# A selective-scan stage on one core: rows of C by DMA, and states written over their decays in PSUM

## What was changed

Rows of C travel with those of B: all 32 rows are stored to DRAM, and one transfer for two units loads a row of B and a row of C, both broadcast, into a tile [128, 2, 512] of a ring of 8. Its slot is taken again when `weigh` is done with it on DVE, not when POOL is. The spreading on PE, the selector and the three bf16 parts are gone, with their semaphores. The two banks of C join those of the decays: there are four (ND), the scan writes its states over its decays in place (`state(u)`), and the ring `h` in SBUF is gone. ACT writes the decay of unit u when `weigh` of unit u-4 is done with the bank; if that unit's segment is even, it first copies the unit's last column out of the bank to `carry`, one column for each unit. `weigh` reads states from PSUM and the row of C from SBUF, and waits for PE's sum of unit u-8 by a semaphore that now counts every sum. POOL waits for the constants before its first memset. The diff, cut to its core (renamings such as `% 2` to `% NF` left out):

```diff
-    RD, RH, RW, RB = 8, 4, 8, 8
+    RD, RW, RB = 8, 8, 8
-    h = sh.take("p (r s) -> p r s", RH * BANK, r=RH)
-    b_sb = sh.take("p (r s) -> p r s", RB * BANK, r=RB)
+    bc_sb = sh.take("p (r k s) -> p r k s", RB * 2 * BANK, r=RB, k=2)
-    Y, C_BANK, DECAY, FRONT = 0, 2, 4, 6
+    Y, DECAY, FRONT = 0, 2, 6
+    NF, ND = 2, 4
+    def state(u):
+        return ps[:, DECAY + u % ND, :]
...
-        def load_b(v):
+        def load_rows(v):
             f, n = v // (UNITS // 2), v % NS
             if v >= RB:
-                eng.wait_ge(drive_ready, 2 * (v - RB) + 2)
-            eng.wait_ge(b_stored, 16 * (f + 1))
-            eng.dma_start(b_sb[:, v % RB, :], b_rows[f % 2, n:n + 1, :].broadcast_to([P, BANK])).then_inc(b_in[v % RB], 16)
+                eng.wait_ge(weighted, 2 * (v - RB) + 2)
+            eng.wait_ge(bc_stored, 16 * (f + 1))
+            rows = bc_rows[f % 2].rearrange("(k n) s -> n k s", k=2)[n:n + 1]
+            eng.dma_start(bc_sb[:, v % RB], rows.broadcast_to([P, 2, BANK])).then_inc(bc_in[v % RB], 16)
...
     def pool(eng):
+        eng.wait_ge(*sh.constants)
-        eng.memset(sel, 0.0).then_inc(sel_ready, 1)
-        for part in range(3):
-            eng.wait_ge(sel_ready, part + 2)
-            eng.affine_select(out=sel, in_=sel, ...)
-        rest_of_rows(0)
-        low_of_rows(0)
...
     def scalar(eng):
-        high_rows(0)
-        mid_rows(0)
-        low_rows(0)
...
-            if u >= 2:
-                eng.wait_ge(scanned, u - 1)
-            eng.activation(ps[:, DECAY + u % 2, :], dt[:, g % 2, m, :], ACT.Exp,
+            if u >= ND:
+                eng.wait_ge(weighted, u - ND + 1)
+                before, m0, n0 = of_unit(u - ND)
+                if before % 2 == 0:
+                    eng.activation(carry[:, n0, m0:m0 + 1], state(u)[:, BANK - 1:BANK], ACT.Copy).then_inc(carried, 1)
+                    eng.wait_ge(carried, before // 2 * UNITS + (u - ND) % UNITS + 1)
+            eng.activation(ps[:, DECAY + u % ND, :], dt[:, g % 2, m, :], ACT.Exp,
                            scale=a_neg[:, g // 4 % 2, m, n:n + 1]).then_inc(decay_ready, 1)
-            if p % 2 and u >= 3:                   # the copy of two last columns, L640 to L646
...
         def weigh(u):
-            eng.wait_ge(c_spread, u // 2 + 1)
             eng.wait_ge(scanned, u + 1)
-            eng.tensor_tensor(hc[:, u % RW, :], h[:, u % RH, :], ps[:, C_BANK + u // 2 % 2, :], ALU.mult).then_inc(weighted, 1)
+            if u >= RW:
+                eng.wait_ge(added_up, u - RW + 1)
+            eng.tensor_tensor(hc[:, u % RW, :], state(u), bc_sb[:, u // 2 % RB, 1, :], ALU.mult).then_inc(weighted, 1)
...
-            eng.tensor_tensor_scan(h[:, u % RH, :], ps[:, DECAY + u % 2, :], drive[:, u % RD, :], first,
+            eng.tensor_tensor_scan(state(u), state(u), drive[:, u % RD, :], first,
                                    ALU.mult, ALU.add).then_inc(scanned, 1)
...
     def tensor(eng):
-        eng.wait_ge(sel_ready, 5)
-        spread(0)
-        spread(1)
-            mm = eng.matmul(ps[:, Y + u % 2, :], sh.ident, hc[:, u % RW, :], start=False, stop=n == NS - 1)
-            if p % 2 and u // 2 + 2 < SEGS * (UNITS // 2):
-                spread(u // 2 + 2)
+            eng.matmul(ps[:, Y + u % 2, :], sh.ident, hc[:, u % RW, :], start=False, stop=n == NS - 1).then_inc(added_up, 1)
```

More of the change, by code:

```diff
@@ L304, in mamba @@
     front_done = sh.sem("mb_front_done")
-    taken = [sh.sem(f"mb_taken{r}") for r in range(2)]
+    taken = [sh.sem(f"mb_taken{r}") for r in range(NF)]
     head_ready, u_copied, tapped, conv = (sh.sem("mb_" + k) for k in ("head_ready", "u_copied", "tapped", "conv"))
     uc_ready, z_ready = sh.sem("mb_uc_ready"), sh.sem("mb_z_ready")
-    hi_ready, rest_ready, mid_ready = sh.sem("mb_hi"), sh.sem("mb_rest"), sh.sem("mb_mid")
-    low_ready, parts_ready = sh.sem("mb_low"), sh.sem("mb_parts")
     exped, logged, soft = sh.sem("mb_exped"), sh.sem("mb_logged"), sh.sem("mb_soft")
     dtu_ready = sh.sem("mb_dtu_ready")
-    b_stored = sh.sem("mb_b_stored")
-    b_in = [sh.sem(f"mb_b_in{r}") for r in range(RB)]
-    c_spread = sh.sem("mb_c_spread")
+    bc_stored = sh.sem("mb_bc_stored")
+    bc_in = [sh.sem(f"mb_bc_in{r}") for r in range(RB)]
     decay_ready, drive_ready = sh.sem("mb_decay"), sh.sem("mb_drive")
-    scanned, weighted, summed = sh.sem("mb_scanned"), sh.sem("mb_weighted"), sh.sem("mb_summed")
+    scanned, weighted, added_up = sh.sem("mb_scanned"), sh.sem("mb_weighted"), sh.sem("mb_added_up")
     gated, carried, x_done = sh.sem("mb_gated"), sh.sem("mb_carried"), sh.sem("mb_x_done")
@@ L471, in pool @@
             v = u // 2
-            eng.wait_ge(b_in[v % RB], 16 * (v // RB + 1))
-            eng.tensor_tensor(drive[:, u % RD, :], dtu[:, g % 2, m, :], b_sb[:, v % RB, :], ALU.mult)\
+            eng.wait_ge(bc_in[v % RB], 16 * (v // RB + 1))
+            eng.tensor_tensor(drive[:, u % RD, :], dtu[:, g % 2, m, :], bc_sb[:, v % RB, 0, :], ALU.mult)\
                 .then_inc(drive_ready, 1)
@@ L553, in rows_of_x @@
             if f:
[L554 to L571, removed]
+                eng.wait_ge(bc_stored, 16 * f)
+            eng.activation(dt_low[0:R, :], ps[0:R, FRONT + k % NF, :], ACT.Copy)
+            eng.activation(bc[0:32, :], ps[R:R + 32, FRONT + k % NF, :], ACT.Copy).then_inc(taken[k % NF], 1)
         def step(f, m):
@@ L576, in step @@
             eng.activation(dt[:, f % 2, m, :], bank(k), ACT.Relu, bias=dtb[:, m:m + 1])
-            eng.activation(ey[:, m, :], bank(k), ACT.Abs, bias=dtb[:, m:m + 1]).then_inc(taken[k % 2], 1)
+            eng.activation(ey[:, m, :], bank(k), ACT.Abs, bias=dtb[:, m:m + 1]).then_inc(taken[k % NF], 1)
         def exponential(f, m):
@@ L587, in copy_z @@
             eng.wait_ge(front_done, k + 1)
-            eng.activation(sz[:, f % 2, m, :], bank(k), ACT.Copy).then_inc(taken[k % 2], 1)
+            eng.activation(sz[:, f % 2, m, :], bank(k), ACT.Copy).then_inc(taken[k % NF], 1)
         def gate_z(f):
@@ L716, in convolve @@
                 else:
-                    ins_.then_inc(taken[k % 2], 1)
+                    ins_.then_inc(taken[k % NF], 1)
         def gate(g, half, q):
             m = 2 * half + q
-            eng.wait_ge(summed, g * M + m + 1)
+            eng.wait_ge(added_up, g * UNITS + (half + 1) * HALF - 1 + q)
             eng.wait_ge(z_ready, g + 1)
@@ L781, in vector @@
             add_out(SEGS - 1, o)
-        eng.wait_ge(taken[use_out(SEGS - 1, 0) % 2], use_out(SEGS - 1, 0) // 2 + 1)
-        eng.wait_ge(taken[use_out(SEGS - 1, 1) % 2], use_out(SEGS - 1, 1) // 2 + 1)
+        for o in range(2):
+            wait_taken(eng, use_out(SEGS - 1, o))
         eng.memset(rem[:, 0:1], 0.0).then_inc(x_done, 1)
@@ L833, in out_projection @@
             mm.then_inc(front_done, 1)
-        def spread(v):
-            g, n = v // (UNITS // 2), v % NS
-            eng.wait_ge(parts_ready, g + 1)
-            eng.matmul(ps[:, C_BANK + v % 2, :], sel[0:96, n, :], parts[0:96, g % 2, :], start=True, stop=True)\
-                .then_inc(c_spread, 1)
         def skip_path(g, half, q):
```

80 lines of the change are left out of this document (22 added, 58 removed).

## The computation

```
u, z  = split(layer_norm(x) @ in_w)                # 512 + 512 columns
u     = silu(causal_conv4(u) + conv_b)
dbl   = u @ xproj_w                                # 64 columns for dt, 16 for B, 16 for C
dt    = softplus(dbl[:, :64] @ dtproj_w + dtproj_b)
A     = -exp(A_log)                                # [512, 16]
h_t   = exp(dt_t * A) * h_{t-1} + (dt_t * u_t) B_t # a state for every channel and every n of 16
y_t   = sum over n of h_t[:, n] * C_t[n]  + u_t * D
x     = x + (y * silu(z)) @ out_w
```

## Baseline

| | |
|---|---|
| executions | 4876.42, 4878.37, 4889.35 us; median 4878.37 |
| profiled execution | 4889.27 us; its span, first to last instruction, 4887.6 us |
| busy in the span | PE 82%, DVE 68%, POOL 46%, ACT 41% |
| recurrent stage | first scan at 83.24 us, last residual add begins at 2146.79 us |

### One profiled run, no edit

The page is one execution under the profiler, slowest core; times in us unless marked ns, Lnnn a source line. Parts: engine busy times, 40 slices in busy tenths (PEclk is TensorE's granted clock), DMA queues, the critical chain, the costliest instruction groups (busy, mean ns, idle before and its releaser), DMA issues. The chain is left out here.

```text
span 4887.6 us, 50670 instructions
## 1 busy us (share of the span) xinstructions
PE 4027.9 (82%) x16032; PEld 2220.7 (45%) x16032; DVE 3347.8 (68%) x5467; ACT 1997.2 (41%) x3277; POOL 2261.5 (46%) x1890
## 2 busy tenths in 40 slices
PE   5888888888888888849747887999968999967898
PEld 1233333333333333324422325888833444656898
DVE  4999999999999999984576654444445555054433
ACT  4666666666566666522223442111121444322100
POOL 6888888888888888920020111444330111000320
PEclk8999999999999999989977887999987999988899
DMA  2122221222222222210024311000042221000000
GB/s 79 60 66 79 65 71 62 67 79 71 66 67 76 65 71 67 70 48 3 1 89 48 47 19 44 27 26 27 1 109 83 44 52 24 9 15 0 26 18 31
DMA packets 223222, 240.90 MB, mean 49 GB/s; under 512 B 100481, under 2 KB 131516, under 8 KB 222716
## 3 DMA queue, kind: packets, MB, share of 16 engines
q1 hardware_dynamic: 222972, 237.82, 18.0%
HBM read 209.58 MB, written 25.69 MB: 48 GB/s over the span
## 5 line engine op out<-in xcount | busy, mean ns | idle before, releaser
L473 POOL TENSOR_TENSOR arena<-arena 128x512 f32<-128x512 f32 x1024 | 1279.7, 1271 | 289.3 <-DVE arena L760 282.2
L760 DVE TENSOR_TENSOR_SCAN arena<-psum,arena 128x512 f32<-128x512 f32 x1024 | 1271.4, 1242 | 91.1 <-POOL arena L473 50.7
L865 PE MATMUL psum<-arena,base 128*128 128x512 f32 x2048 | 1108.4, 641 | 270.0 <-DVE arena L735 264.4
L638 ACT ACTIVATE psum<-arena 128x512 f32<-128x512 f32 x1024 | 704.5, 689 | 772.9 <-DVE arena L760 769.6
L865 PEld LDWEIGHTS psum<-arena,base 128*128 128x128 f32 x2048 | 355.6, 196 | 909.2 <-DVE arena L735 752.2
L224 POOL TENSOR_TENSOR rounded<-arena,rounded 128x512 fp32r<-128x512 f32 (+2 forms) x181 | 315.3, 1748 | 803.0 <-DVE rounded L220 803.0
L735 DVE TENSOR_TENSOR arena<-arena,psum 128x512 f32<-128x512 f32 x1024 | 673.6, 658 | 0.0
L230 PE MATMUL psum<-rounded 128*128 128x256 f32 (+1 forms) x1728 | 561.4, 325 | 37.4 <-DVE arena L1650 17.9
L231 PE MATMUL psum<-rounded 128*128 128x256 f32 (+1 forms) x1728 | 560.8, 325 | 2.3 <-issue 2.3
L232 PE MATMUL psum<-rounded 128*128 128x256 f32 (+1 forms) x1728 | 559.9, 324 | 0.0
L1119 DVE TENSOR_REDUCE arena<-psum 128x1 f32<-128x512 f32 (+3 forms) x768 | 402.6, 554 | 194.7 <-PE psum L1182 133.3
(11 more groups left out here) (283 smaller groups left out, 5365.4 us busy)
## 6 DMA issues: line engine op xcount, KB each, us to landing
arena<-mb_b_rows SPq DMA_DIRECT2D x512, 256.0 KB, 3.1
arena<-L_ffn_w SPq DMA_DIRECT2D x34, 512.0 KB, 4.3
arena<-f_parts SPq DMA_DIRECT2D x96, 128.0 KB, 7.0
arena<-l_parts SPq DMA_DIRECT2D x96, 128.0 KB, 6.2
l_v<-arena SPq DMA_DIRECT2D x16, 512.0 KB, 3.5
arena<-l_v SPq DMA_DIRECT2D x32, 256.0 KB, 4.3
f_parts<-arena SPq DMA_DIRECT2D x24, 256.0 KB, 2.4
l_parts<-arena SPq DMA_DIRECT2D x24, 256.0 KB, 2.3
```

The source lines that it names most:

```text
L473: eng.tensor_tensor(drive[:, u % RD, :], dtu[:, g % 2, m, :], b_sb[:, v % RB, :], ALU.mult)\
L638: eng.activation(ps[:, DECAY + u % 2, :], dt[:, g % 2, m, :], ACT.Exp, scale=a_neg[:, g // 4 % 2, m, n:n + 1]).then_inc(decay_ready, 1)
L760: eng.tensor_tensor_scan(h[:, u % RH, :], ps[:, DECAY + u % 2, :], drive[:, u % RD, :], first, ALU.mult, ALU.add).then_inc(scanned, 1)
L865: mm = eng.matmul(ps[:, Y + u % 2, :], sh.ident, hc[:, u % RW, :], start=False, stop=n == NS - 1)
```

## Expected

DVE was taken to bound the loop, each unit costing its two instructions. Prologue -9.7, ACT's lateness -24 and the scan's output +2 sum to -31.7 us, from 4878.4 to 4847 us; range 4818 to 4888.

## Timing with the edit

Change in run time: -0.66%.

The kernel after took 4848.03 us (median of 5 executions, 4841.03 to 4855.19), the kernel before beside it 4878.37 (5 executions, 4872.52 to 4889.35): a ratio of 0.9934, 95% interval 0.9915 to 0.9953: a small gain, but clear of the scatter. The forecast was 4847. The profiled execution of after took 4843.81 us around a span of 4842.1.

The account below looks back on a forecast made before the run.

Parts of the forecast that it names:

- Prologue: Before the loop: POOL's softplus of segment 0 starts without waiting for all ACT's exponentials, so the first scan comes 9.7 us earlier.
- ACT's lateness: In the loop: ACT may begin decays 1.2 us earlier, so DVE's lateness falls from 42.0 to 17.7 us, gain 24.
- the covered ends: At each DVE wait for ACT: a scan's last 0.08 us overlap the next instruction, added to the listed idle.
- The ring's lead: ACT's decays: released by `weigh` of u-4, 0.07 us behind scan u-2's start, instead of at that scan's end; 1.2 us earlier.
- the 0.1 allowed in each even segment: At p = 44 to 51, where ACT has copy, decay and softplus: 0.1 us lateness per even segment, eight segments.
- The scan's output: DVE's scan writing PSUM instead of SBUF: 2 ns more a scan, 2 us over 1024 scans.
- The nearest row (L712): DVE instruction whose PSUM and SBUF writes took 750 and 748 ns, taken as the price of the scan's PSUM write.
- Rival A: Between scan and product: the end of a scan into PSUM isn't covered, up to 82 us, 4929 us; chance 0.17.
- Rival C: The scan gets shorter, as ACT's PSUM writes do: 17 to 30 ns give 4830 to 4816 us; chance 0.08.
- The product: DVE's multiplication of states by the row of C: no change in cost, no idle ahead of it; 0 us.
- Roles exchanged: 0: DVE's multiplication by the row of C: one SBUF and one PSUM operand before and after, so no cost.
- DMA and what left PE and POOL: Doubled transfer bytes stay hidden by 11 us of cover; spreads off PE and subtractions off POOL gain nothing; 0 us.

Follow-up runs that it names:

- the run with the old order: The changed kernel, but POOL's softplus of segment 0 again begins only after the last of ACT's four logarithms; 4861.0 us in one execution.
- half the traffic: The changed kernel loading only the row of B, which the product reads too, C left out of the computation; 4852.39 us in one execution.
- the kernel with silu moved: The changed kernel with silu of z moved from p = 60 to p = 28 of the next segment, beside silu of u; 4839.05 us, ratio 0.9910.

## Afterwards

### Why the prediction was right

*Prologue, forecast -9.7, measured -8.9.* The mechanism is the one told; the run with the old order gives 7.9 to 8.3 us back. ACT's first exponential came at 42.73 us instead of 41.92, 0.8 later than in the earlier trace rows, and this moved softplus with it. The forecast took the time of a step ahead of the change as fixed; in the nine traces of kernels whose code up to there is after's, it ranges from 41.69 to 43.29, so the 0.8 lies within scatter.

*ACT's lateness, forecast from 42.0 to 17.7, measured 45.9 to 16.2* (14.9 + 16 x 0.08, the covered ends added as in the forecast; 45.9 is the forecast's 42.0 and 3.9 that it missed). The ring's lead is the one told. Term by term: even segments 1.32 for 1.38, odd 0.73 for 0.76, segment 0 at p = 33 0.53 for 0.53, and nothing for the 0.1 allowed in each even segment at p = 44 to 51. With three banks that stretch does cost 0.15 to 0.19 us a unit, so the loss is there, and four banks hide it. The forecast had the lateness of before too small. The 0.19 us that it put at p = 49 is scan 48's, and beside it, at p = 47 and 49 to 52 of every even segment, 40 distances from product to scan lie at 0.62 to 0.75 us where 0.58 is usual, 3.9 us in sum. The trace lists no wait there, but in all 40 the scan starts 0.03 us behind the end of its decay, so this is ACT's lateness as well, as here in the kernel before, 0.74 us from product to scan:

```profile
446.48 0.66 DVE L735 TENSOR_TENSOR arena<-arena,psum 128x512 f32<-128x512 f32 x1
446.51 0.67 ACT L638 ACTIVATE psum<-arena 128x512 f32<-128x512 f32 x1
...
447.22 1.22 DVE L760 TENSOR_TENSOR_SCAN arena<-psum,arena 128x512 f32<-128x512 f32 x1
```

With four banks they are gone. Copies that split the rows of C stood in this stretch before; how much of the 3.9 us was theirs is not shown.

*The scan's output, forecast +2, measured -6.* The nearest row (L712) gave the size, a few ns, but not the sign. Rival A, the uncovered end, would have shown 1.24 us from scan to product instead of 1.157: it is out. Rival C has its sign and a third of its size. The Trainium skill's table in "VectorE: DVE Perf Modes" (section on the TRN2 errata) gives a PSUM source 62 cycles more than an SBUF source; charged likewise to this write, an estimate from the table is 65 ns more a scan. The table says nothing of a write, and this write shows no such price: the distance from scan to product fell by 6 ns.

*The product, forecast 0, measured +11 ns, 11 us.* This is the term that failed. "Roles exchanged: 0" took two kinds of placement as one because each has an operand in either memory. The runs show instead that the placement costs: with the states in PSUM the next instruction begins 11 ns later, and half the traffic and the other order of operands leave that unchanged; why is open. It nearly cancels the 6 us of the scan and the 3.9 us of small gaps, neither of which was forecast: that is luck.

*A term that no step named, -3.7 us:* the small two-SBUF-input instruction, whose wait is the rest of a POOL instruction, took 0.43 us on average instead of 0.68 to the next scan, since it falls at another place in POOL's stream. In before, in the segment whose line of after is shown above:

```profile
358.60 0.53 DVE L701 SCALAR_TENSOR_TENSOR arena<-arena 128x4 f32<-128x4 f32 x1
```

It was luck of phase, as the kernel with silu moved shows by losing it (0.76) and the ring of three banks too (0.98).

*DMA and what left PE and POOL, forecast 0.* Right by the kernel with half the traffic. A transfer of 512 KB landed in 4.8 us, not 3.9, within the 11 us of cover.

In sum for the stage: -8.9 - 25.8 - 3.9 - 6 + 11 - 3.7 = -37.3, beside 37.7 in the trace. Against the forecast's 31.7 that is 6 us more, and the medians show 30.3: within what executions of one kernel scatter. The total was nearer than its terms deserved.

### What to carry to other kernels

A ring's depth is worth what the late producer's longest detour needs: compute the lead that each added bank gives, place by place. At the long detours, p = 32 and p = 60, the lateness came out to a tenth of a microsecond with four banks and, from segment 1 on, with three; delays too short to be listed as waits have to be looked for in the distances between starts. Before a tile moves from PSUM to SBUF, see which DVE instruction then has two SBUF inputs beside a busy POOL; here it would have turned a gain of 0.7% into a loss of 4%. And when a removed wait doesn't come back in full, line the kernels up instruction by instruction: the remainder sits at a few named places.

### What the runs showed of the hardware

- A DVE instruction with two SBUF inputs of only 128x4 elements ended within 0.03 us of the end of a POOL instruction in 147 of its 150 occurrences in ten traces (344.65 and 344.64; 346.32 and 346.30), and from segment 1 on took 0.23 to 1.22 us there. In segment 0 of after it ran from 89.20 to 92.65, through the rest of one drive and two more behind it, and ended 0.02 us behind the third. Of the three others, two began 0.07 us behind the start of a drive and took 0.14 us, while that drive took 1.35 us for the usual 1.27; one took 0.36 us while POOL's addition for softplus (L416, 1.9 us) ran on.
- Where the scan writes PSUM, the next scan began 0.590 us after a product's start, where it writes SBUF 0.579 (before) and 0.583 (states in SBUF, no drive in the way); scan to product was 1.157 to 1.158 against 1.163 in both.
- Four DVE instructions of 128x1 with a column as factor stand 0.12 us apart, aggregations of 128x2 0.07.
